# Dummy products, coefficient sets and row loads in another order at the start, and statistics products between the mixing products

**Profiler page.** One profiled execution on the slowest core, in us unless ns is written; L12 is line 12 of the kernel. 1 busy time (PEld: TensorE's weight loads), 2 busy tenths in 40 slices (PEclk: granted clock), 3 DMA queues, 4 the chain that ended last, 5 costly groups with the idle time before them and its releaser, 6 DMA issues.

```text
span 1201.4 us, 16038 instructions; the slowest of 8 cores (1197.1 to 1201.4 us)
## 1 busy us (share of the span) xinstructions
PE 1181.8 (98%) x6388; PEld 990.1 (82%) x6388; DVE 978.4 (81%) x1152; ACT 583.0 (49%) x982; POOL 134.2 (11%) x245
## 2 busy tenths in 40 slices
PE   7999999999999999999999999999999999999998
PEld 6888888777777777777777777777799999999998
DVE  3477755699999999999899999998874786777887
ACT  4133333566565656575657666563120344333455
POOL 2011102001010101010101011010200111111100
PEclk9999999999999999999999999999998999999999
DMA  9889985375757576665756575546949878877524
GB/s 237 231 227 246 235 200 180 92 167 154 205 139 184 137 198 146 189 154 161 168 167 160 156 181 146 152 99 140 287 135 246 262 249 252 263 254 242 194 115 161
DMA packets 44170, 225.57 MB, mean 188 GB/s; under 512 B 6940, under 2 KB 8197, under 8 KB 28054
## 3 DMA queue, kind: packets, MB, share of 16 engines
q0 software_dynamic: 20704, 119.95, 39.7%
q1 hardware_dynamic: 23130, 101.53, 28.7%
q10 hardware_dynamic: 262, 3.07, 0.8%
HBM read 147.10 MB, written 77.41 MB: 187 GB/s over the span
## 4 chain that ended last, share of the span: by engine, by line
PE 87%; DVE 9%; ACT 2%; issue 1%; DMA 1%; ACTq 0%; DVEq 0%
PE banks L770 48%; PE banks L1035 15%; PE banks L970 10%; PE banks L786 8%; DVE v_sum_a L1094 4%; DVE v_sum_b L1094 3%; PE banks L755 1%; PE banks L843 1%; DVE x_turned L1080 1%; PE banks L891 1%; PE banks L862 1%; PE banks L822 1%; DMA v_x<-in_lag_t 1%; ACT x_turned L1426 1%; ACT v_last_tap L1492 0%
## 5 line engine op out<-in xcount | busy, mean ns | idle before, releaser
L770 PE MATMUL banks<-x_moving,x_turned 128*128 128x480 f32 x3072 | 756.8, 402 | 0.0
L770 PEld LDWEIGHTS banks<-x_moving,x_turned 128*128 128x128 f32 x3072 | 582.2, 190 | 156.2 <-issue 66.0
L1094 DVE SCALAR_TENSOR_TENSOR v_sum_b<-v_rows_b,v_dw,v_sum_b 96x1024 f32<-96x1024 f32 (+1 forms) x161 | 271.5, 1710 | 16.3 <-ACT v_sum_b L1488 13.7
L1094 DVE SCALAR_TENSOR_TENSOR v_sum_a<-v_rows_a,v_dw,v_sum_a 96x1024 f32<-96x1024 f32 (+2 forms) x168 | 273.0, 1648 | 11.1 <-ACT v_sum_a L1488 7.8
L1608 ACT ACTIVATE y<-banks,bias_all 128x128 f32<-128x128 f32 x384 | 109.3, 367 | 162.2 <-PE banks L1035 162.2
L1426 ACT ACTIVATE x_moving<-x_turned_raw 128x768 fp32r<-128x768 f32 x110 | 87.7, 836 | 119.1 <-PE banks L770 113.6
L1356 DVE TENSOR_TENSOR bands<-constants,spread 128x264 f32<-128x264 f32 x384 | 140.7, 425 | 0.8 <-PE banks L1035 0.2
L786 PE MATMUL banks<-v_x,w_fold 96*96 96x512 f32 x256 | 131.5, 594 | 2.1 <-ACT v_rows_a L1466 2.1
L1080 DVE TENSOR_TENSOR x_turned<-x_turned_raw,x_turned 128x1152 fp32r<-128x1152 f32 x64 | 86.4, 1350 | 52.8 <-ACT x_turned L1426 52.8
L970 PE MATMUL banks<-out_w,v_in 97*128 97x128 f32 x1016 | 124.4, 282 | 0.6 <-DVE x_even L1313 0.6
L970 PEld LDWEIGHTS banks<-out_w,v_in 97*128 97x128 f32 x1016 | 121.0, 198 | 0.8 <-issue 0.7
(11 more groups left out here) (227 smaller groups left out, 661.5 us busy)
## 6 DMA issues: line engine op xcount, KB each, us to landing
x_turned_raw<-in_x_tiles SPq DMA_DIRECT2D x64, 576.0 KB, 7.3
v_x<-in_x POOLq DMA_DIRECT2D x48, 768.0 KB, 10.9
v_in<-v SPq DMA_DIRECT2D x32, 768.0 KB, 6.0
v<-v_last_tap POOLq DMA_DIRECT2D x31, 768.0 KB, 10.9
x_in<-in_x_blocks SPq DMA_DIRECT2D x24, 768.0 KB, 8.3
out<-y POOLq DMA_DIRECT2D x72, 256.0 KB, 5.3
v<-v_sum_a POOLq DMA_DIRECT2D x16, 768.0 KB, 7.4
v<-v_sum_b POOLq DMA_DIRECT2D x16, 768.0 KB, 7.5
```

The costliest lines, as they stand in the source:

```text
L770: ins = nc.tensor.matmul(bank(k)[:, 0:LAGN], xt[:, slot, start:start + 128], xm[:, first:first + 5, p * C:(p + 1) * C], start=(r == 0 and ...
L1094: return nc.vector.scalar_tensor_tensor(made, rows, v_dw[:, t:t + 1], made, ALU.mult, ALU.add)
```

**Timings so far.**

| what | value |
|---|---|
| time before, median | 1200.45 us |
| profiled execution, its own time | 1203.2 us |
| span of its slowest core (6) | 1201.4 us (cores 1197.1 to 1201.4) |
| TensorE busy | 1181.8 us, 98% of the span |
| VectorE busy | 978.4 us, 81% |
| ScalarE busy | 583.0 us, 49% |
| TensorE share of the chain that ended last | 87% |
| mean granted TensorE clock of core 6 | 0.995 |
| DMA | 225.57 MB, mean 188 GB/s; 231 to 247 GB/s in most slices of the first 150 us |

**Reference program.**

```python
# layer 0: channel attention inside heads of 16 channels
q, k, v = split(depthwise3x3(conv1x1(_gn(x), qkv_w), qkv_dw_w))
q, k    = q / norm(q, axis=pixels), k / norm(k, axis=pixels)
attn    = softmax(einsum('bhcn,bhdn->bhcd', q, k) * 16 ** -0.5)
x       = x + conv1x1(einsum('bhcd,bhdn->bhcn', attn, v), proj_w)
# layer 1: depthwise 3x3 whose taps depend on the image
g       = _gn(x)
hid     = sigmoid(batch_norm(mean(g, axis=pixels) @ w1.T))
taps    = (hid @ w2.T + b2).reshape(96, 3, 3)
x       = x + depthwise3x3(g, taps) + bias
```

**Modification.** Before the first block, TensorE now runs dummy products (6, 6, 3 and 3, one group as each of the first moving halves arrives; they write bank 0, which the first block's first product overwrites) and only two coefficient groups, of one lag and of two lags; the other ten lags follow in five groups of two, behind the blocks 3, 7, 11, 15 and 19. A group takes its first two products over both lags at once. Row 2 is loaded first, then rows 0 and 1; rows 3 and 4 are loaded first without their outer columns, which follow in transfers of their own, and the statistics loads wait for the last of these. VectorE and ScalarE take the rows in the new order. In the mixing stage the "hidden" product moves one unit earlier, and the "dynamic" and "spread" products are no longer made in one run after a unit's half but singly between the mixing products of a half.

```diff
 V_FIRST = 122
-COEFS_FIRST = 9
+WARM = [6, 6, 3, 3]
+COEF_SETS = 7
+SETS_FIRST = 2
+COEF_STEP = 4
 V_STEP = (BLOCKS - 2 - V_FIRST) / (NU * UP)
+SPLIT_ROWS = range(HALO + 1, FIRST_ROWS)
+def outer_part(line):
+    return line.rearrange("p (n c) -> p n c", c=HALO * C)[:, 0:(2 * HALO + PHASES) // HALO:(HALO + PHASES) // HALO, :]
 def coefs_after(block):
-    return [COEFS_FIRST + block] if COEFS_FIRST + block < NL else []
+    p = SETS_FIRST + block // COEF_STEP
+    return [p] if block % COEF_STEP == COEF_STEP - 1 and p < COEF_SETS else []
+def set_lags(p):
+    return slice(max(2 * p - 1, 0), 2 * p + 1)
-PE_STATS = {(0, 1): "v_quad", (1, 1): "x1_squares", (2, 1): "means1", (4, 1): "hidden", (5, 1): "dynamic",
-            (6, 1): "turned", (7, 0): "spread"}
-DVE_STATS = {(0, 1): "v_quad", (1, 1): "x1_squares", (2, 1): "scale", (5, 1): "dynamic", (6, 1): "turned",
+PE_STATS = {(0, 1): "v_quad", (1, 1): "x1_squares", (2, 1): "means1", (3, 1): "hidden", (5, 1): "turned"}
+DVE_STATS = {(0, 1): "v_quad", (1, 1): "x1_squares", (2, 1): "scale", (4, 1): "dynamic", (5, 1): "turned",
              (7, 0): "spread", (7, 1): "bands"}
-ACT_STATS = {2: "std1", 4: "gate"}
+ACT_STATS = {2: "std1", 3: "gate"}
+DYNAMIC_IN, SPREAD_IN = (4, 1), (7, 0)
...
                 if row >= RAW_RING:
-                    sp.wait_ge(xm_written, row - RAW_RING + 1)
+                    sp.wait_ge(xm_written, max(row - RAW_RING + 1, FIRST_ROWS))
                     if is_inner(row - RAW_RING):
                         sp.wait_ge(lo_written, inner_before(row - RAW_RING + 1))
                 a, b = (0, LINE) if is_inner(row) else (HALO * C, (HALO + PHASES) * C)
                 sp.dma_start(raw[:, i, a:b], x_tiles[row, :, a:b]).then_inc(raw_loaded[i], 16)
-            for row in range(RAW_RING):
+            for row in (HALO, 0, 1):
                 row_load(row)
+            for row in SPLIT_ROWS:
+                a, b = HALO * C, (HALO + PHASES) * C
+                sp.dma_start(raw[:, row, a:b], x_tiles[row, :, a:b]).then_inc(raw_loaded[row], 16)
+            for row in SPLIT_ROWS:
+                sp.dma_start(outer_part(raw[:, row, :]), outer_part(x_tiles[row])).then_inc(outer_loaded[row - HALO - 1], 16)
+            row_load(FIRST_ROWS)
             b = CONSTS["ident"][1]
...
-            pool.wait_ge(raw_loaded[(FIRST_ROWS - 1) % RAW_RING], ((FIRST_ROWS - 1) // RAW_RING + 1) * 16)
+            pool.wait_ge(outer_loaded[-1], 16)
             for i in range(NU):
...
-            def lag_coefs(d):
-                if d == 0:
+            def lag_coefs(p):
+                if p == 0:
                     pe.wait_ge(lag_taps_loaded, 32)
-                if d >= 2:
-                    pe.wait_ge(setup_taken, d - 1)
-                room = bank(coef_bank(d))
+                else:
+                    pe.wait_ge(setup_taken, p)
+                lags_of = set_lags(p)
+                n = lags_of.stop - lags_of.start
+                rooms = [bank(T_BANK), bank(V_BANK)]
                 for half in range(2):
-                    nc.tensor.matmul(room[0:C, half * QK:(half + 1) * QK], taps[:, half * C:(half + 1) * C],
-                                     taps_lag[:, d, 0:QK], start=True, stop=True)
-                nc.tensor.matmul(room[0:C, 2 * QK:2 * QK + C], taps[:, QK:3 * C], taps_lag[:, d, QK:3 * C],
-                                 start=True, stop=True).then_inc(setup_pe, 1)
+                    nc.tensor.matmul(rooms[half][0:C, 0:n * QK], taps[:, half * C:(half + 1) * C],
+                                     taps_lag[:, lags_of, 0:QK], start=True, stop=True)
+                for i in range(n):
+                    ins = nc.tensor.matmul(rooms[i][0:C, 2 * QK:2 * QK + C], taps[:, QK:3 * C],
+                                           taps_lag[:, lags_of.start + i, QK:3 * C], start=True, stop=True)
+                ins.then_inc(setup_pe, 1)
...
             small = bank(V_BANK)
-            for d in range(COEFS_FIRST):
-                lag_coefs(d)
+            for row in range(HALO + 2):
+                pe.wait_ge(xm_written, row + 1)
+                for _ in range(WARM[row]):
+                    nc.tensor.matmul(bank(0)[:, 0:LAGN], xm[:, HALO, 0:128], xm[:, HALO, 0:LAGN], start=True, stop=True)
+                if row >= HALO:
+                    lag_coefs(row - HALO)
             for blk in range(BLOCKS):
                 lag_products(blk // PHASES, blk % PHASES)
                 for d in coefs_after(blk):
                     lag_coefs(d)
                 if blk == EARLY + 1:
                     pe.wait_ge(ident_loaded, 16)
-                    pe.wait_ge(setup_taken, NL)
+                    pe.wait_ge(setup_taken, COEF_SETS)
                     dve("squares0")
...
                                                    stop=True)
+                            if (u, h) == DYNAMIC_IN:
+                                dynamic_piece(s % 2 * UB + j)
+                            elif (u, h) == SPREAD_IN:
+                                spread_piece(s % 2 * UB + j)
                     ins.then_inc(mixed, 1)
...
                     step(nc.tensor.matmul(bank(6)[0:RED, 0:1], w_1T[:, :], gm1[:, 6:7], start=True, stop=True))
-                elif part == "dynamic":
-                    act("gate")
-                    pe.wait_ge(w_2T_loaded, 16)
-                    for t in range(TAPS):
-                        ins = nc.tensor.matmul(bank(4)[0:C, t:t + 1], w_2T[:, t, :], hid[:, :], start=True, stop=True)
-                    step(ins)
                 elif part == "turned":
                     dve("bias_diag")
                     step(nc.tensor.transpose(bank(6)[0:TAPS, 0:C], vec1[:, 0:TAPS], ident_c))
                     step(nc.tensor.matmul(bank(5)[:, 0:C], const_("ones", C), bias_diag[:, :], start=True, stop=True))
-                elif part == "spread":
+            def pieces_of(n, b):
+                return range(n * b // (2 * UB), n * (b + 1) // (2 * UB))
+            def dynamic_piece(b):
+                if b == 0:
+                    act("gate")
+                    pe.wait_ge(w_2T_loaded, 16)
+                for t in pieces_of(TAPS, b):
+                    ins = nc.tensor.matmul(bank(4)[0:C, t:t + 1], w_2T[:, t, :], hid[:, :], start=True, stop=True)
+                    if t == TAPS - 1:
+                        step(ins)
+            def spread_piece(b):
+                if b == 0:
                     dve("bias_row")
                     pe.wait_ge(select_loaded, 16)
-                    for i in range(12):
-                        ins = nc.tensor.matmul(bank(4 + i // 4)[:, i % 4 * C:(i % 4 + 1) * C],
-                                               sel[:, i * 128:(i + 1) * 128], taps_t[:, :], start=True, stop=True)
-                    step(ins)
+                for i in pieces_of(12, b):
+                    ins = nc.tensor.matmul(bank(4 + i // 4)[:, i % 4 * C:(i % 4 + 1) * C],
+                                           sel[:, i * 128:(i + 1) * 128], taps_t[:, :], start=True, stop=True)
+                    if i == 11:
+                        step(ins)
...
-            def keep_coefs(d):
-                dve.wait_ge(setup_pe, d + 1)
-                half = 0.5 if d == 0 else 1.0
-                room = bank(coef_bank(d))
-                nc.vector.tensor_scalar(coef_first[:, d, :], room[0:C, 0:2 * QK], half, None, ALU.mult)
-                nc.vector.tensor_scalar(coef_v[:, d, :], room[0:C, 2 * QK:2 * QK + C], half, None,
-                                        ALU.mult).then_inc(setup_taken, 1)
-            for row in range(HALO, FIRST_ROWS):
-                for d in range(3 * (row - HALO), 3 * (row - HALO) + 3):
-                    keep_coefs(d)
+            def keep_coefs(p):
+                dve.wait_ge(setup_pe, p + 1)
+                half = 0.5 if p == 0 else 1.0
+                lags_of = set_lags(p)
+                n = lags_of.stop - lags_of.start
+                rooms = [bank(T_BANK), bank(V_BANK)]
+                for k in range(2):
+                    nc.vector.tensor_scalar(coef_first[:, lags_of, k * QK:(k + 1) * QK],
+                                            rooms[k][0:C, 0:n * QK].rearrange("c (d a) -> c d a", a=QK), half, None,
+                                            ALU.mult)
+                for i in range(n):
+                    ins = nc.vector.tensor_scalar(coef_v[:, lags_of.start + i, :], rooms[i][0:C, 2 * QK:2 * QK + C], half,
+                                                  None, ALU.mult)
+                ins.then_inc(setup_taken, 1)
+            low_half(HALO)
+            for p in range(SETS_FIRST):
+                keep_coefs(p)
+            for row in range(HALO + 1, FIRST_ROWS):
                 low_half(row)
...
                 if is_inner(row):
+                    if row in SPLIT_ROWS:
+                        eng.wait_ge(outer_loaded[row - HALO - 1], 16)
                     copy(xt[:, row % RING, 0:LINE], raw[:, row % RAW_RING, :]).then_inc(hi_written, 1)
...
```

(16 more changed lines are left out.)

**Outcome.** New time over old: 1.0053, so slower.

The kernel with the change took 1206.67 us (median of 17 runs) against 1200.49 us before (17 runs): ratio 1.0053, 95% interval 1.0032 to 1.0073. It is slower by half a per cent, and outside the predicted range. The medians are over all runs; every ratio, interval and count of executions here leaves out the executions in which the cores of one die ran longer at a lower granted clock (four of the 17 after). The profiled execution took 1205.04 us, and its slowest core is core 2.

A forecast was written before the change was run, and what follows sets the result against it. TensorE was taken to bound the kernel nearly everywhere, losing time by a late start and half clock. Net 11 us at the start and 4 us in the mixing stage: 1200.45 - 15 = 1185 us, range 1178 to 1195.

The forecast's parts named there:

- Interleaving should spare most of these 5 us: Mixing stage: clock falls behind one-column and spread products mostly avoided, less a short wait for the gate: 4 us.
- The case it started from: Mixing stage: clock at 0.52 behind the run of one-column products, 32 products taking 7.09 us where 3.8 is usual.
- the forecast of 11 net: Start: work done 14 us earlier, less 2 us for clock falls and 1 us for statistics loads.
- The size of the deduction at the start: Start: 2 us taken off for a clock that falls again behind some coefficient groups.
- where it reckoned 8: Coefficient groups after the first block starts: the ten remaining lags need 8 us.
- The statistics loads: Start: 1 us taken off for loads that must keep up with a stage already close to full on DMA.
- The gate: Mixing stage: a short wait, with one unit less to hide in, allowed for within the 4 us gain.
- Its route to a slower kernel: Blocks: later nine-row groups each drop the clock, twenty blocks run mostly at 0.45 us, ending near 1208 us; slower by over 2%: 0.03.

The follow-up runs named there:

- The front alone: Kernel after with the mixing stage put back as before (dynamic and spread products each in one run, hidden one unit later): 1195.38 us, ratio 0.9957.

**Why the prediction was wrong.**

The main cause of the measured outcome: the dynamic products (24 rows) and the spread products (9 rows) were put one by one between mixing products of 97 rows, and each such alternation costs TensorE time, and its clock falls as well. The mixing part of the change alone, on the kernel before, took 1213.4 us against 1200.3; with the same order of products but operands padded with zeros to 97 rows the kernel took 1192.3 us, where it takes 1206.7 without. The order is the same in these two, only the rows differ (and the place of two small loads). With the order alone undone, each group made in one run, the kernel took 1195.0 us. The forecast was 15 us faster and the kernel was 6.2 us slower: of these 21 us about 16 lie in the mixing stage (4 us to be won, 11.6 lost) and about 6 at the start (11 us to be won, 4.9 won).

Point by point:

- **"Interleaving should spare most of these 5 us" (a gain of 4 us): the step that failed, in sign and size.** The prediction reasoned that the clock fell since tiny products came in one run, and that spreading them out would keep TensorE active. It put the cost of alternating at nothing, so that a dynamic piece would take what it takes in a run, 0.18 us, beside 0.23 for a mixing product. The trace after shows 0.25 + 0.42 us for a dynamic piece and a mixing product, and 0.39 + 0.42 for a spread piece, at nearly the full clock. For the two halves that makes 1.9 us (5.41 less 3.5) and about 2.7 us (a half of four times 0.81 and four times 1.03 us is 7.4, less 4.65), 4.6 us together. The clock then falls anyway, to 0.54 and 0.50, and costs the rest: 3.1 us inside the spread half (10.47 less 7.4), 2.9 us behind the dynamic one (6.70 less 3.77) and 0.9 us behind the spread one (8.10 less 7.18). The sum is 11.5 us; the stage was 10.6 us longer on core 0 and 12.1 us longer on core 2 than on core 0 before.
- **The case it started from was not the usual one.** The fall behind the dynamic run, 7.09 us for 32 instructions, was read from the slowest core of the kernel before. Six of eight cores took 3.77 us there. These 3 us were lost on two cores, the two slowest of that execution (1201.4 and 1200.8 us; the others 1198.5 us at most), which took 1203.2 us. Of twelve other executions of the kernel before with a span for each core, eleven have no core above 1198.9 us. So the 3 us were hardly in the median of 1200.45 us from which they were taken off. The fall around the spread products was (7.18 us for 48 instructions on all eight cores, 5.39 at full clock).
- **Where it was right on the mechanism, the start.** It forecast that TensorE would reach the first block at about 17 us instead of 22.6, at full clock, and that its work would be 14 us earlier from there on. Measured on core 0: at 15.4 us, and 13.4 us earlier at the mixing stage, with 0.23 us a product from the first one on. But core 0 gained most. Over the eight cores the first mixing product came 7 to 13.4 us earlier, 10.5 on average, near the forecast of 11 net; from the slowest core before to the slowest core after it was 7.4 us.
- **The size of the deduction at the start was off.** It took off 2 us for a clock that falls behind coefficient groups. On the slowest core of the profiled run (granted 0.61 and 0.63 from 16 to 25 us; two of eight cores had such a fall) it cost 3.1 us in the second group and the first 24 products. Another 2.4 us were lost since the rows came later than on the fastest core (first dummy at 8.10 and not 5.85 us), for which it had no term. The core reached the mixing stage at 882.6 us, the fastest at 877.0. The metric is the slowest of eight cores, and at least two had a fall in each profiled run with this front. Five groups of two lags took 1.80 us each, 9 us where it reckoned 8. The front alone, forecast as 11 us net, measured 4.9 us on the metric (1195.4 against 1200.3 us) and 10 us between the fastest cores (1187.1 against 1197.1 us). In that run the clock also fell behind the dynamic products on seven of eight cores, 1.6 us on the slowest.
- **What it feared and what did not come.** The statistics loads kept up: the 7.4 us that the slowest core had won at the end of the first row stage (180.2 us, and 187.6 on the slowest core before) were still 7.4 us at the first mixing product. The gate was not waited for. Its route to a slower kernel, nine-row groups between the blocks dropping the clock each time, named a time near the one measured, but it is not what happened, so the nearness is chance: after 25 us the slowest core stays at 1.00 through all five groups, 7.27 us for each round of four blocks and a group.

Why the clock differs between cores that run the same program: the Trainium skill, "TensorE: Matmul & The Clock Gate", section "What's actually happening", says that activity is watched in a window that runs freely and does not start with the kernel, so that the same kernel changes over at different products. The trace agrees in that the cores differ: 0.93 on four cores and 1.00 on three in the same run of the front alone, from 7.5 to 60 us. The rows too come at different times on the cores, but that does not settle it: in the profiled run of the kernel after, the clock fell on cores whose first dummy started at 6.33 and 8.10 us and not on those with 5.85, 7.44 and 8.30 us.

What stays open: how much of the fall of the clock is due to the gaps of the alternation and how much to few rows as such. In one run, with no alternation, the nine-row products are still followed by a fall (7.18 to 8.80 us for 48 instructions, on all eight cores), and padded to 97 rows they are not (5.39 us on all eight), with alternation and all. The dynamic pieces were followed by a fall on one core of eight even when padded (5.31 us for 32, not 3.68). Spread products in one run and padded were not tried. That speaks for few rows as such, without proving it.

**What to carry to other kernels.**

Small products that are to fill the gaps of large ones should contract as many rows as their neighbours; padding with zeros cost TensorE nothing that the trace shows (it was worth 14 us here), if the padding is made on the chip and not brought by longer transfers ahead of loads that are waited for. Price an interleaved product by rows of an interleaving, never by those of a run. Where the clock falls on two or more of eight cores in each execution, count the fall in full, since the slowest core is likely to have had it; and before a fall is counted as time to be won, look whether the median execution has it or only the profiled one.

**What the runs showed of the hardware.**

- Alternation of products of 24 or 9 rows with those of 97: 0.67 and 0.81 us a pair; with 97 rows throughout, 0.42 and 0.45 us.
- The granted clock of the profile does not show the slow start: in the kernel before it reads 1.00 from 22 to 50 us on all eight cores, where products still take 0.45 us until about 47 us on the slowest, twice what they take at full clock.
- Products over nine rows (96 columns) in a run by themselves, 24 instructions in 2.9 us, were followed by a fall of the clock; the same products on 97 rows, 88 of them zeros, were not, even interleaved.
- Padded transfers of 909 KB in place of 135 KB, at the same places in the queue and ahead of 4.6 MB that were waited for, delayed the first mixing product on every core (903.1 to 910.6 us; 877.0 to 882.6 us with the short transfers). Meanwhile the DMA moved 39 GB/s for 15 us where it otherwise moved 246.
